# A DLRM tower with nine tables selected by one-hot products, 18 gathered, gram weights of 108 columns, and extraction and stores by tile

## The chip, the cores and the metric

The kernel runs on one core of one Trainium2 chip. The metric is the device time of one execution in microseconds (us). The median of three runs of the kernel before is 449.35 us (447.72 to 449.56).

## The reference

For 2048 samples it looks up one row of 128 floats in each of 27 tables (ids differ per sample and table), takes all dot products between the 27 rows of a sample, keeps the 351 pairs f > g, and puts them between two copies of a given row of 128 (`bottom`). That goes through a two-layer MLP and a last projection. All in float32.

```python
e = stack([tbl_f[ids[:, f]] for f in range(27)], axis=1)   # 2048 x 27 x 128
x = einsum('bfd,bgd->bfg', e, e).reshape(B, 27*27)[:, TRIL_IDX]
h = concatenate([bottom, x, bottom], axis=1)               # 2048 x 607
h = maximum(h @ W_top1 + b_top1, 0)                        # 607 x 512
h = maximum(h @ W_top2 + b_top2, 0)                        # 512 x 256
y = h @ W_top3                                             # 256 x 1
```

Eight tables have 1000 rows, eleven 1250, seven 12500 and one 125000.

## The kernel before, in words

**Tiling.** The batch is cut into 16 tiles of 128 samples; two tiles make a half (256 samples), two halves a round. The first round is written out, the other three are a loop of every engine (`rounds`, L195), and a `last` part follows.

**Two ways to a table row.** The eight tables of 1000 rows lie in SBUF, each split in a high and a low part of type fp32r (`tab_hi`, `tab_lo`) and in eight chunks of 125 rows. VectorE compares the ids with a chunk's row numbers (`onehots`, L438: a one-hot of 125 x 512, two tables of 256 samples side by side, in a ring of four), and TensorE multiplies high and low part by it (`select`, L313), which gives the rows transposed, dimension by sample. The other 19 tables are gathered by GpSimd with one indirect DMA per table and tile (L281) into four tile slots (`emb`). A slot is filled anew for the next round when TensorE has transposed it (`rows`, L326; `rows_ready`), and for that VectorE copies the next ids (`ids_now`, L495). ScalarE copies both kinds from PSUM into `embT` (L548 for selected, L557 for gathered rows), whose layout is sample by 32 feature places, the last five of them zero.

**Gram products** (`products`, L339). Four samples (a quad) at a time: the weights are the four samples' 32 places, 128 columns, and the moving side their 26 first features, 104 columns. Each float32 product shows as two records, 64 per tile. The quad's four own blocks lie on the diagonal. Eight quads are a span; two spans fit PSUM. VectorE and ScalarE take spans in turn and copy the four diagonal blocks of 32 x 208 into `inter` (`extract`, L412).

**Through DRAM and back.** When a half is extracted, SyncE stores `inter` (L239), waits for it, and loads the 351 pair rows as 28 pieces of consecutive pairs (packs, L214) into `packed`, pair by sample. ScalarE and VectorE split them in high and low (L537, L470). The MLP of a half (`top`: layer 1 L366 to L368, 48 products; layer 2 L377, 16 records; layer 3 L383, 4 records; ReLUs on ScalarE L571) runs at the end of the next half, after its gram products; `bottom_rows` (L348) transposes the `bottom` rows for it. SyncE stores the result `y` (L245). After the last half GpSimd issues nine of the packs.

**Order of a half on TensorE:** selection of 8 tables (128 products), 38 transposes, products of tile 1, bottom rows, products of tile 2, MLP of the half before. PSUM has four banks (`work`) for all but the products, taken in a ring; ScalarE frees them (`copied`). TensorE takes its turn by counting semaphores, in an order fixed by hand.

## Time and profile before

| | before |
|---|---|
| median of three runs | 449.35 us |
| the profiled execution | 447.36 us |
| its span, first to last instruction | 445.3 us |
| TensorE busy (matmuls) | 382.9 us, 86% |
| GpSimd busy | 313.7 us, 70% |
| VectorE, ScalarE busy | 202.0 and 188.7 us |
| mean granted TensorE clock | 0.95 |
| DMA | 46.43 MB, 32824 packets |

The span is split by engine; an engine's busy time leaves out waits and the issue of DMAs by SyncE and ScalarE. GpSimd's gathers count as busy while it makes their descriptors. Matmul records overlap, so the distance from one start to the next (the pitch) says more than the mean duration. The granted clock is 1.00 at TensorE's upper level (2.4 GHz) and 0.50 at the lower (1.2 GHz).

### The profile page before, as it was taken

How to read it: one execution, taken by the hardware profiler on the slowest of the kernel's cores; microseconds unless marked ns; L12 is line 12 of the kernel's file. 1: busy time of each engine (PE TensorE's matmuls, PEld its weight loads, DVE VectorE, ACT ScalarE, POOL GpSimd, SP SyncE). 2: the span in 40 equal slices, each digit the busy share in tenths (PEclk: the TensorE clock that was granted, in tenths of full speed). 3: DMA queues.
4: the chain of work that ended last, by engine and by line, in shares of the span. 5: the costliest groups of instructions: out<-in, count | busy, mean ns of one | idle time of the engine just before them, and what ended most of it. 6: DMA issues, size and time to landing. Idle time of an engine off the chain costs nothing.

```text
span 445.3 us, 8707 instructions
## 1 busy us (share of the span) xinstructions
PE 382.9 (86%) x2912; PEld 354.6 (80%) x2912; DVE 202.0 (45%) x454; ACT 188.7 (42%) x345; POOL 313.7 (70%) x320
## 2 busy tenths in 40 slices
PE   0676269964999989997999999997999799998988
PEld 0674169963998989896998889896989699897976
DVE  2895015940426734390517533482509233582500
ACT  2328113345332564238332563347432843247432
POOL 5888777777777777777777777777777777772050
PEclk9998559995899999998999999999999989999999
DMA  8777111442132322424142413333142313222030
GB/s 242 208 209 232 54 53 55 141 139 85 53 133 72 126 91 79 127 72 149 50 137 71 157 55 122 78 78 137 53 148 73 141 53 130 78 83 96 10 100 2
DMA packets 32824, 46.43 MB, mean 104 GB/s; under 512 B 21516, under 2 KB 24138, under 8 KB 31652
## 3 DMA queue, kind: packets, MB, share of 16 engines
q0 software_dynamic: 10096, 20.06, 15.9%
q1 hardware_dynamic: 19280, 15.94, 11.6%
q10 hardware_dynamic: 3428, 10.16, 6.4%
q8 instruction: 12, 0.20, 0.2%
q14 instruction: 8, 0.07, 0.0%
HBM read 39.31 MB, written 6.82 MB: 104 GB/s over the span
## 4 chain that ended last, share of the span: by engine, by line
POOL 68%; issue 21%; PE 8%; DMA 1%; POOLq 0%; ACT 0%; DVE 0%; DVEq 0%; ACTq 0%
POOL emb L281 68%; PE gram L339 3%; PE work L377 2%; PE work L366 1%; PE work L368 1%; PE work L367 1%; DMA ids_all<-in_ids 1%; DMA emb<-in_tbl,ids_now 1%; PE work L383 1%; PE work L348 0%; PE work L326 0%; POOLq L199 0%; DVE x_lo L477 0%; ACT botT L563 0%; ACT bot L574 0%
## 5 line engine op out<-in xcount | busy, mean ns | idle before, releaser
L281 POOL DMA_INDIRECT emb<-in_tbl,ids_now x228 | 225.8, 990 | 69.5 <-issue 69.5
L438 DVE TENSOR_SCALAR onehot<-ids_bc,row_idf 125x512 fp32r<-125x512 int32 x260 | 125.6, 526 | 67.5 <-PE work L313 66.6
L313 PE MATMUL work<-onehot,tab_hi 125*128 125x256 f32 x512 | 126.1, 288 | 18.1 <-DVE onehot L438 17.8
L313 PE MATMUL work<-onehot,tab_lo 125*128 125x256 f32 x512 | 124.9, 285 | 0.0
L339 PE MATMUL gram<-embT 128*128 128x104 f32 x1024 | 124.3, 284 | 0.0
L339 PEld LDWEIGHTS gram<-embT 128*128 128x128 f32 x1024 | 123.3, 201 | 0.3
L313 PEld LDWEIGHTS work<-onehot,tab_hi 125*128 125x128 f32 x512 | 99.5, 194 | 21.4 <-issue 16.8
L313 PEld LDWEIGHTS work<-onehot,tab_lo 125*128 125x128 f32 x512 | 99.6, 194 | 0.0
L281 POOL DMA_INDIRECT emb<-in_tbl,ids_all x76 | 81.3, 1070 | 25.7 <-issue 22.9
L326 PE MATMUL work<-ident,emb 128*128 128x128 f32 x304 | 50.4, 301 | 40.6 <-DMA emb<-in_tbl,ids_all 21.9
L326 PEld LDWEIGHTS work<-ident,emb 128*128 128x128 f32 x304 | 35.1, 150 | 54.5 <-DMA emb<-in_tbl,ids_all 24.9
L557 ACT COPY embT<-work 128x512 f32<-128x512 f32 (+1 forms) x80 | 69.4, 1025 | 19.8 <-PE work L326 19.8
L412 ACT COPY inter<-gram 32x208 f32<-32x208 f32 x128 | 41.4, 324 | 76.7 <-PE gram L339 75.5
L412 DVE COPY inter<-gram 32x208 f32<-32x208 f32 x128 | 47.4, 370 | 55.7 <-PE gram L339 54.4
L548 ACT COPY embT<-work 128x512 f32<-128x512 f32 x32 | 34.9, 1108 | 79.1 <-PE work L313 79.1
L571 ACT ACTIVATE h<-work,b 128x256 f32<-128x256 f32 x48 | 20.2, 473 | 46.4 <-PE work L368 26.4
L495 DVE COPY ids_now<-ids_all 128x19 int32 (+1 forms) x16 | 3.1, 197 | 78.8 <-PE work L326 78.8
L366 PE MATMUL work<-x_hi,w_hi 128*128 128x256 f32 (+1 forms) x128 | 36.9, 288 | 1.4 <-DVE x_lo L477 1.4
L368 PE MATMUL work<-x_hi,w_lo 128*128 128x256 f32 (+1 forms) x128 | 36.2, 283 | 0.0
L367 PE MATMUL work<-x_lo,w_hi 128*128 128x256 f32 (+1 forms) x128 | 36.2, 283 | 0.0
L377 PE MATMUL work<-h,w 128*128 128x256 f32 x128 | 28.9, 379 | 0.0
L377 PEld LDWEIGHTS work<-h,w 128*128 128x128 f32 x128 | 23.7, 190 | 2.9
(36 smaller groups left out, 151.6 us busy)
## 6 DMA issues: line engine op xcount, KB each, us to landing
ids_bc<-in_sel_ids ACTq DMA_DIRECT2D x8, 1024.0 KB, 4.9
grams<-inter SPq DMA_DIRECT2D x8, 832.0 KB, 3.8
emb<-in_tbl,ids_now POOLq DMA_INDIRECT x228, 2.5
inter<-in_tbl SPq DMA_DIRECT2D x3, 448.0 KB
packed<-in_tbl SPq DMA_DIRECT2D x3, 448.0 KB
emb<-in_tbl,ids_all POOLq DMA_INDIRECT x76, 2.5
ids_bc<-in_sel_ids SPq DMA_DIRECT2D x1, 1024.0 KB, 5.4
bot<-in_bottom SPq DMA_DIRECT2D x8, 128.0 KB, 2.2
```

The source lines that it names most:

```text
L281: pool.indirect_dma_start(out=emb[:, t, f, :], out_offset=None, in_=gather_tables[f], in_offset=bass.IndirectOffsetOnAxis(ap=idx[:, t, f:f ...
L313: mm = nc.tensor.matmul(out[:, cols], part[0:K, PAIR * j + i, c, :], onehot[0:K, at % OH_RING, cols], start=(c == 0 and i == 0 and part is ...
L326: last = nc.tensor.transpose(out[:, j * P:(j + 1) * P], emb[:, t, f, :], ident[:, :])
L339: last = nc.tensor.matmul(gram[:, n % 2, j, 0:QUADS * NG], four.rearrange("d s f -> d (s f)"), four[:, :, 0:NG], start=True, stop=True)
L366: nc.tensor.matmul(out, w1_hi[0:k, c, cols], x_hi[0:k, c, :], start=(n == 0), stop=False)
L367: nc.tensor.matmul(out, w1_hi[0:k, c, cols], x_lo[0:k, c, :], start=False, stop=False)
L368: last = nc.tensor.matmul(out, w1_lo[0:k, c, cols], x_hi[0:k, c, :], start=False, stop=(n == CH))
L377: last = nc.tensor.matmul(out, w2[:, c, m * P:(m + 1) * P], h1[:, c, :], start=(c == 0), stop=(c == M1 - 1))
L412: last = copy(inter[own, :, at:at + SPAN], gram[own, n % 2, :, s * NG:(s + 1) * NG].rearrange("f j g -> f g j"))
L438: nc.vector.tensor_scalar(onehot[0:K, at % OH_RING, :], ids_bc[0:K, PAIR * j:PAIR * (j + 1), :].rearrange("p i n -> p (i n)"), row_idf[0:K ...
L548: nc.scalar.copy(embT[:, :, :, f:f + PAIR].rearrange("d i b f -> d f (i b)"), work[:, (HALF_BANK[h] + j) % BANKS, :].rearrange("d (f b) -> ...
L557: nc.scalar.copy(embT[:, i, :, f:f + k].rearrange("d b f -> d f b"), work[:, (HALF_BANK[h] + ROWS_AT[i] + g) % BANKS, 0:k * P].rearrange(" ...
```

## The change

- **Nine tables selected, 18 gathered.** A table of 1250 rows joins, in ten chunks of 125. Selected tables are taken in fours: a one-hot covers four tables (1024 columns), for the ninth alone 256; the ring has three. 26 one-hots per half (8, 8 and 10) in place of 32.
- **Unrolled halves.** No loop registers: all eight halves are written out. Three tile slots for gathered rows instead of four, each group of rows freed on its own; ids are read from `ids_all`, so the copies into `ids_now` go. The gathered groups are of 3, 4, 3, 4 and 4 tables.
- **Gram weights of 108 columns.** `embT` has 27 places per sample, so four samples are 108 columns; the moving side stays 104.
- **One extraction per span.** ScalarE copies the whole 108 x 832 block of a span; VectorE extracts nothing. In return VectorE copies every second group of gathered rows into `embT` (`rows_out`).
- **Stores by tile.** The four diagonal blocks are picked by four DMAs per tile; 28 packs per tile, of 32 samples per quad part in place of 64, so 56 packs and eight stores per half.
- **Order on TensorE:** selection, rows and products of the first tile, layer 1 of the half before, bottom rows, rows of the second tile, layer 2, two spans, layer 3, two spans. So the MLP of a half no longer follows its successor's products.
- **y is stored on ScalarE's queue**, and the load of the next `ids_bc` moves from ScalarE's queue to SyncE's. The last tile's packs are spread over SyncE, ScalarE and GpSimd (10, 9, 9).
- Start: ids of two tiles are loaded ahead of the rest; the three staging places of tables all lie in `inter`; the layer 1 weights are loaded by SyncE after the first split.

The core of the diff (lines removed are mostly left out, they stand in the kernel above):

```diff
-HALF = ROUND // 2
+HALF = 2 * P
-GROUP = BANK // P
-PAIR = BANK // HALF
+BANKS = 4
+SELECTED = 9
-SELECTED = 8
-OH_RING = 4
+RING = 3
+TILE_SLOTS = 3
...
+        def load_packs(eng, t, packs, loaded):
             for f, g, n, c, k in packs:
-                eng.dma_start(packed[k:k + n, par, c, :].rearrange("k (s n) -> k s n", s=QUADS),
-                              src[:, f, g:g + n, :].rearrange("s k n -> k s n")).then_inc(packs_pool[c] if pool else packs_loaded[par][c], 16)
-
...
+            def store(t):
+                sp.wait_ge(extracted, (t + 1) * GRAMS)
+                for q in range(QUADS):
+                    sp.dma_start(grams[t, q, 1:NF, :, :], inter[q * NF + 1:(q + 1) * NF, q * NG:(q + 1) * NG, :]).then_inc(stored, 16)
+                sp.wait_ge(stored, 16 * QUADS * (t + 1))
+            for h in range(HALVES):
+                if h + 1 < HALVES:
+                    sp.wait_ge(onehot_ready, (h + 1) * NOH)
+                    sp.dma_start(ids_bc[:, :, :], sel_ids[h + 1].to_broadcast([P, NSEL, HALF])).then_inc(ids_bc_loaded, 16)
+                store(2 * h)
+                if h:
+                    sp.wait_ge(packed_split, CH * h)
+                load_packs(sp, 2 * h, PACKS, packs_loaded)
+                if h + 1 < HALVES:
+                    is_filled(sp, "bottom", h)
+                    sp.dma_start(bot[:, :, :], bottom_v[h + 1]).then_inc(bot_loaded, 16)
+                store(2 * h + 1)
+                load_packs(sp, 2 * h + 1, PACKS if h + 1 < HALVES else PACKS[0::3], packs_loaded)
+            sp.wait_ge(y_stored, 16 * HALVES)
...
+            pool.wait_ge(ids_loaded[0], 16)
+            for t in range(TILES):
+                if t == 2:
+                    pool.wait_ge(ids_loaded[1], 16)
+                for g, features in enumerate(GROUPS):
+                    if t >= TILE_SLOTS:
+                        is_filled(pool, "rows", t - TILE_SLOTS, g)
+                    for f in features:
+                        pool.indirect_dma_start(
+                            out=emb[:, t % TILE_SLOTS, f, :], out_offset=None, in_=gather_tables[f],
+                            in_offset=bass.IndirectOffsetOnAxis(ap=ids_all[:, t, f:f + 1].bitcast(U32), axis=0),
+                        ).then_inc(gathered[t % TILE_SLOTS][g], 16)
+            pool.wait_ge(packed_split, CH * (HALVES - 1))
+            pool.wait_ge(stored, 16 * QUADS * TILES)
+            load_packs(pool, TILES - 1, PACKS[2::3], packs_pool)
...
+            def take_bank(*key):
+                b, n = use[key]
+                if n:
+                    pe.wait_ge(freed[b], n)
+                return work[:, b, :]
+            def select(h, j):
+                four, k, chunks = FOURS[j]
+                banks = [take_bank("select", h, j, b) for b in range(-(-len(four) // 2))]
+                for c in range(chunks):
+                    at = h * NOH + ONEHOTS.index((j, c))
+                    pe.wait_ge(onehot_ready, at + 1)
+                    for i, f in enumerate(four):
+                        if h == 0 and c == 0:
+                            pe.wait_ge(table_lo, TABLE_ORDER.index(f) + 1)
+                        out = banks[i // 2][:, i % 2 * HALF:(i % 2 + 1) * HALF]
                         for part in (tab_hi, tab_lo):
+                            mm = nc.tensor.matmul(out, part[0:k, CHUNK_AT[f] + c, :], onehot[0:k, at % RING, i * HALF:(i + 1) * HALF],
+                                                  start=(c == 0 and i % 2 == 0 and part is tab_hi),
+                                                  stop=(c == chunks - 1 and part is tab_lo), skip_group_check=True)
                     mm.then_inc(onehot_used, 1)
...
+            def products(t, us):
+                for b, n in enumerate(upto["rows", t, NGR - 1]):
+                    pe.wait_ge(freed[b], n)
+                for u in us:
+                    n = t * GRAMS + u
+                    if n >= 2:
+                        pe.wait_ge(extracted, n - 1)
+                    for q in range(SPAN):
+                        a = (u * SPAN + q) * QUADS
+                        four = embT[:, t % 2, a:a + QUADS, :]
+                        last = nc.tensor.matmul(gram[0:ROWS, n % 2, q, 0:COLS], four.rearrange("d s f -> d (s f)"),
                                                 four[:, :, 0:NG], start=True, stop=True)
                     last.then_inc(grammed, 1)
...
+            for h in range(HALVES):
+                for j in range(len(FOURS)):
+                    select(h, j)
+                rows(2 * h)
+                products(2 * h, range(GRAMS))
+                if h:
+                    mlp1(h - 1)
+                bottom_rows(h)
+                rows(2 * h + 1)
+                if h:
+                    mlp2(h - 1)
+                products(2 * h + 1, range(2))
+                if h:
+                    mlp3(h - 1)
+                products(2 * h + 1, range(2, GRAMS))
+            mlp1(HALVES - 1)
+            mlp2(HALVES - 1)
+            mlp3(HALVES - 1)
+        def rows_out(eng, copy, t, g):
+            f, k = GROUPS[g][0], len(GROUPS[g])
+            is_filled(eng, "rows", t, g)
+            copy(embT[:, t % 2, :, f:f + k],
+                 bank("rows", t, g)[:, 0:k * P].rearrange("d (f n) -> d n f", n=P)).then_inc(freeing("rows", t, g), 1)
...
+            def one_hot(h, n):
+                j, c = ONEHOTS[n]
+                four, k, chunks = FOURS[j]
+                at = h * NOH + n
+                if n == 0:
+                    dve.wait_ge(ids_bc_loaded, 16 * (h + 1))
+                if at >= RING:
+                    dve.wait_ge(onehot_used, at - RING + 1)
+                nc.vector.tensor_scalar(onehot[0:k, at % RING, 0:len(four) * HALF],
+                                        ids_bc[0:k, four[0]:four[-1] + 1, :].rearrange("p i n -> p (i n)"),
+                                        row_idf[0:k, ROW_AT[chunks] + c:ROW_AT[chunks] + c + 1], None, ALU.is_equal).then_inc(onehot_ready, 1)
...
+                for n in range(NOH):
+                    if h == 0 and ONEHOTS[n][1] == 0:
+                        for _ in FOURS[ONEHOTS[n][0]][0]:
+                            split_table(tables)
+                            tables += 1
+                    one_hot(h, n)
+                for g in range(1, NGR, 2):
+                    rows_out(dve, nc.vector.tensor_copy, 2 * h, g)
+                if h:
+                    split_packed(h - 1)
+                else:
+                    split_w1_bottom()
+                    split_w1()
+                split_bottom(h)
+                for g in range(1, NGR, 2):
+                    rows_out(dve, nc.vector.tensor_copy, 2 * h + 1, g)
+            split_packed(HALVES - 1)
...
+            def select_out(h, j):
+                four, k, chunks = FOURS[j]
+                act.wait_ge(onehot_used, h * NOH + max(x for x, one in enumerate(ONEHOTS) if one[0] == j) + 1)
+                for b in range(-(-len(four) // 2)):
+                    two = four[2 * b:2 * b + 2]
+                    f, n = NGA + two[0], len(two)
+                    nc.scalar.copy(embT[:, :, :, f:f + n], bank("select", h, j, b)[:, 0:n * HALF].rearrange("d (f i p) -> d i p f", f=n, p=P)
+                                   ).then_inc(freeing("select", h, j, b), 1)
+            def extract(t, u):
+                n = t * GRAMS + u
+                act.wait_ge(grammed, n + 1)
+                if t:
+                    act.wait_ge(stored, 16 * QUADS * t)
+                nc.scalar.copy(inter[0:ROWS, :, u * SPAN:(u + 1) * SPAN],
+                               gram[0:ROWS, n % 2, :, 0:COLS].rearrange("f q g -> f g q")).then_inc(extracted, 1)
...
+            def result(h):
+                is_filled(act, "mlp3", h, 0)
+                if h:
+                    act.wait_ge(y_stored, 16 * h)
+                nc.scalar.copy(y[:, :], bank("mlp3", h, 0)[0:1, 0:HALF]).then_inc(freeing("mlp3", h, 0), 1)
+                is_freed(act, "mlp3", h, 0)
+                act.dma_start(out_v[h], y[:, :].rearrange("o (t s b) -> o t s b", t=2, s=QUADS)).then_inc(y_stored, 16)
+            for h in range(HALVES):
+                if h:
+                    act.wait_ge(grammed, 2 * h * GRAMS)
+                for j in range(len(FOURS)):
+                    select_out(h, j)
+                for g in range(0, NGR, 2):
+                    rows_out(act, nc.scalar.copy, 2 * h, g)
+                extract(2 * h, 0)
+                if h:
+                    round_packed(h - 1)
+                for u in range(1, GRAMS):
+                    extract(2 * h, u)
+                if h:
+                    relu1(h - 1)
+                round_bottom(h)
+                for g in range(0, NGR, 2):
+                    rows_out(act, nc.scalar.copy, 2 * h + 1, g)
+                if h:
+                    relu2(h - 1)
+                for u in range(GRAMS):
+                    extract(2 * h + 1, u)
+                    if h and u == 1:
+                        result(h - 1)
+            last = HALVES - 1
+            act.wait_ge(packed_split, CH * last)
+            act.wait_ge(stored, 16 * QUADS * TILES)
+            load_packs(act, TILES - 1, PACKS[1::3], packs_loaded)
+            round_packed(last)
+            relu1(last)
```

## Rows read from the trace of the kernel before

**Rows 1.** The page: busy shares, engines of the last chain, a DMA issue (us to landing)

```profile
PE 382.9 (86%) x2912; PEld 354.6 (80%) x2912; DVE 202.0 (45%) x454; ACT 188.7 (42%) x345; POOL 313.7 (70%) x320
...
POOL 68%; issue 21%; PE 8%; DMA 1%; POOLq 0%; ACT 0%; DVE 0%; DVEq 0%; ACTq 0%
...
emb<-in_tbl,ids_now POOLq DMA_INDIRECT x228, 2.5
```

**Rows 2.** L281: duration in ns (min/median/max), first and last start us

```profile
L281 POOL DMA_INDIRECT emb<-in_tbl,ids_now x228: 940/944/1272, 108.7 to 402.8; - x114
```

**Rows 3.** Windows of one half, cut where TensorE's stages begin: us, busy (x instructions)

```profile
235.72:251.15 15.43, 15.43 (x129) 15.43 (x129) 14.65 (x31) 4.42 (x7) 12.18 (x11) 1.00 0.26 70
251.15:258.32 7.17, 5.49 (x40) 4.02 (x39) 0.21 (x1) 6.97 (x9) 5.34 (x7) 1.00 0.56 196
258.32:272.97 14.65, 14.65 (x132) 14.56 (x131) 8.00 (x21) 6.95 (x18) 10.99 (x13) 1.00 0.18 52
272.97:283.51 10.54, 10.50 (x71) 8.86 (x69) 0.49 (x1) 3.82 (x10) 8.10 (x9) 1.00 0.46 150
```

**Rows 4.** Timeline of GpSimd (start us, us): gathers 36 and 72

```profile
55.65 0.94 POOL L281 DMA_INDIRECT emb<-in_tbl,ids_all  x1 [0.30 <-issue]
...
102.49 0.94 POOL L281 DMA_INDIRECT emb<-in_tbl,ids_all  x1 [0.30 <-issue]
```

**Rows 5.** Timeline of VectorE: eight one-hots of the first phase

```profile
25.88 3.30 DVE L438 TENSOR_SCALAR onehot<-ids_bc,row_idf 125x512 fp32r<-125x512 int32 x8
```

**Rows 6.** L428 and L470, VectorE's splits, ns min/median/max

```profile
L428 DVE TENSOR_TENSOR tab_lo<-inter,tab_hi x3: 1215/1218/1226, 10.0 to 29.1; 125x1024 fp32r<-125x1024 f32 x3
...
L470 DVE TENSOR_TENSOR x_lo<-packed,x_hi x24: 402/410/426, 92.2 to 434.8; 128x256 fp32r<-128x256 f32 x16, 95x256 fp32r<-95x256 f32 x8
```

**Rows 7.** Timeline of TensorE: start us, us from first to last end, instructions

```profile
110.86 2.55 PE L339 MATMUL gram<-embT 128*128 128x104 f32 x11
...
113.72 1.95 PE L339 MATMUL gram<-embT 128*128 128x104 f32 x16
...
251.15 1.98 PE L326 MATMUL work<-ident,emb 128*128 128x128 f32 x16
...
278.81 3.62 PE L377 MATMUL work<-h,w 128*128 128x256 f32 x16
```

**Rows 8.** L557, L412, L562 and L571 on ScalarE, ns min/median/max

```profile
L557 ACT COPY embT<-work x80: 819/1066/1122, 38.6 to 407.4; 128x512 f32<-128x512 f32 x64, 128x384 f32<-128x384 f32 x16
...
L412 ACT COPY inter<-gram x128: 322/323/327, 67.2 to 421.6; 32x208 f32<-32x208 f32 x128
...
L562 ACT CAST x_hi<-work x8: 372/372/373, 120.8 to 431.4; 128x256 fp32r<-128x256 f32 x8
...
L571 ACT ACTIVATE h<-work,b x48: 467/474/477, 131.6 to 442.2; 128x256 f32<-128x256 f32 x48
```

**Rows 9.** L383: the weight load of one column, ns min/median/max

```profile
L383 PEld LDWEIGHTS work<-h,w x32: 79/80/82, 136.0 to 442.7; 128*1 128x1 f32 x32
```

**Rows 10.** Timeline of SyncE's queue: 28 packs with constant addresses

```profile
83.05 12.23 SPq L214 DMA_DIRECT2D packed<-grams  x28
```

**Rows 11.** SyncE's stores (L239) first, then GpSimd's packs (L214): landing

```profile
DMA to landing us min/median/max: 3.4/3.8/4.0
...
DMA to landing us min/median/max: 2.1/2.3/3.4
```

**Rows 12.** Waits: us in total, times, longest

```profile
PE work L326 <- DMA emb<-in_tbl,ids_all: 21.9, 8, 4.0
```

**Rows 13.** Timeline of GpSimd: its nine packs after the last half

```profile
426.12 5.71 POOL L214 DMA_DIRECT2D packed<-grams  x9 [22.38 <-PE work L368]
```

**Rows 14.** Windows: a stretch in which TensorE waited, with its granted clock (PEclk)

```profile
100.00:110.60 10.60, 4.54 (x19) 3.00 (x18) 0.00 (x0) 5.61 (x7) 8.16 (x9) 0.50 0.30 98
```

**Rows 15.** Timeline of GpSimd: gathers beside one-hots and without, start us, us

```profile
290.80 1.15 POOL L281 DMA_INDIRECT emb<-in_tbl,ids_now  x1 [0.30 <-issue]
...
30.30 2.08 POOL L281 DMA_INDIRECT emb<-in_tbl,ids_all  x1 [0.30 <-issue]
```

More of the change, by code:

```diff
@@ new lines, in take, with take_mlp @@
+    def take(*key):
+        n = use["next"] = use.get("next", -1) + 1
+        use[key] = (n % BANKS, used[n % BANKS])
+        used[n % BANKS] += 1
+        if key[0] != "select":
+            fill[key] = len(fill) + 1
+        upto[key] = list(used)
+    def take_mlp(h, *layers):
+        for layer in layers:
+            for m in range({"mlp1": 2, "mlp2": M2, "mlp3": 1}[layer]):
+                take(layer, h, m)
+    for h in range(HALVES):
+        for j, (four, _, _) in enumerate(FOURS):
+            for b in range(-(-len(four) // 2)):
+                take("select", h, j, b)
+        for g in range(NGR):
+            take("rows", 2 * h, g)
+        if h:
+            take_mlp(h - 1, "mlp1")
+        take("bottom", h)
+        for g in range(NGR):
+            take("rows", 2 * h + 1, g)
+        if h:
+            take_mlp(h - 1, "mlp2", "mlp3")
@@ L351, in top, with mlp1 @@
-            def top(half, before, at):
-                pe.wait_ge(w1_split, W1_SPLITS)
-                pe.wait_ge(copied, before + 1)
-                blocks = [work[:, (at + 1 + m) % BANKS, 0:HALF] for m in range(M1)]
+                    last = nc.tensor.transpose(out[:, b * P:(b + 1) * P], bot[:, b, :], ident[:, :])
+                last.then_inc(filled, 1)
+            def mlp1(h):
+                if h == 0:
+                    pe.wait_ge(w1_split, 3)
+                blocks = [take_bank("mlp1", h, m // 2)[:, m % 2 * HALF:(m % 2 + 1) * HALF] for m in range(M1)]
```

563 lines of the change are left out of this document (199 added, 364 removed).

## The prediction

> **What bounds the kernel now.** I read the page first: busy shares and the chain that ended last [rows 1]. TensorE is busy 86% of the span, but the chain runs for 68% through GpSimd's gathers (L281), another 21% being the pause ahead of each. The forms of L281 say why [rows 2]: gather 77 starts at 108.7 us and gather 304 at 402.8, so 227 of them take 294.1 us, 1.296 us each, and none waits for anyone. A half of the batch (256 samples, two tiles of 19 gathers) therefore costs 49.2 us on GpSimd.
>
> Then what TensorE needs for a half, stage by stage, in one where gathers hardly held it up [rows 3]: selection 15.43, transposed rows 7.17, gram products 14.65, MLP 10.54, together 47.8 us. So TensorE is only 1.4 us per half behind GpSimd. Taking gathers away pays only until TensorE's 47.8 us is the bound. Both sums have to be made anew, and the larger one decides.
>
> **GpSimd after the change.** 18 gathers per tile, 288 in all, 36 per half: 36 x 1.296 = 46.6 us. It holds three tiles' slots instead of four, so tile t+3 waits for the transposes of tile t. The second tile's transposes come some 15 us behind the first's (products 6.3, layer 1 5.8, rows 3), while its gathers take 23.3; so the first's lag their own landing by 8 us at least, and two tiles' gathers (46.6 us) lie in between. I cost the wait at nothing; the cover is 38 us. The start stays: gather 36 starts at 55.65 and gather 72 at 102.49 [rows 4], and these become the ends of tiles 1 and 3.
>
> **TensorE per half after the change**, from 47.8:
> - Ninth table: 1250 rows are 10 chunks of 125, times two parts, 20 matmuls of 256 columns at 15.43/128 = 0.1205 us, 2.4 us. Here each one-hot of 256 columns feeds only 0.24 us of TensorE. Eight one-hots of 512 columns took VectorE 3.30 us in the first phase, 0.41 each [rows 5]. Its splits cost 0.41 for 256 elements and 1.22 for 1024 [rows 6], 1.05 ns per element, by which 512 would be 0.68; a one-hot is so much quicker that two elements must go at a time. I estimate 0.15 + 0.52 ns per column: 0.28 for 256 and 0.68 for 1024. Ten at 0.28 plus a hand-over are 3.0 us: **+3.0** (bounds 2.4 and 10 x 0.41 = 4.1). For the eight tables the wide one-hot (0.68; at most 2 x 0.41) stands against eight matmuls, 0.96: TensorE stays the slower, and three are made ahead. Nothing.
> - Transposes: 36 instead of 38, at 0.114 [rows 7], 4.1 us. New waits: products of the first tile follow its rows directly, so the last copy (ScalarE, 1.07 for 512 elements [rows 8]) is bare, 1.2. The second tile's rows stand behind layer 1 of the MLP and need its banks: four ReLUs (0.47 each), the rounding (0.37) and VectorE's split (0.41) end about 2.3 us after layer 1, where the fourth group would like to start at 1.5: 0.8. Total 6.1 for 7.17: **-1.1** (bounds -2.5 if the copies write faster in their new runs of four elements, +0.5).
> - Gram weights: the 64 records of a tile sit 0.1117 us apart at the 2.4 GHz level ((1.95-0.27)/15) and 0.213 at the 1.2 GHz level ((2.55-0.42)/10) [rows 7]. 0.213 is 256 cycles: twice the 128 columns of weights. The moving side, twice 104, would be 173 ns. So the weight load sets the pitch. Loads do get shorter with fewer columns: 80 ns for one column in L383 [rows 9]. With 108 columns 0.1117 x 108/128 = 0.0942 (bounds: 0.087, the moving side, and 0.1117, nothing gained). 128 records x 0.0175: **-2.2**.
> - Extraction: one copy of 832 elements per span on ScalarE in place of four of 208 on either engine. From 0.323 for 208 and 0.372 for 256 [rows 8], about 1 ns per element, 0.96 us; TensorE needs 1.5 per span, two spans are in flight. Where three roundings of packed rows (0.37 each) stand between two extractions TensorE loses some 0.2: **+0.2**.
> - MLP: ReLUs of layer 1 now lie under the second tile's rows, those of layer 2 under its products. Bare matmuls are 48 x 0.12 + 20 x 0.216 [rows 7] = 10.1 for 10.54: **-0.4**. The result's copy and its store, now issued by ScalarE, lie between extractions with slack; nothing, and with no slack some 0.8, a copy and an issue of 0.4 each.
>
> Sum 47.8+3.0-1.1-2.2+0.2-0.4 = **47.3 us** against GpSimd's 46.6. TensorE becomes the bound, by little.
>
> **Stores by tile.** SyncE's work doubles in number: eight stores and 56 packs per half instead of one and 28. Where addresses were constants, as they all are now, 28 packs took 12.23 us, 0.437 each [rows 10]. Per tile: extraction 1.0, four issues 1.6, landing 3.4 to 3.8, packs 12.2, landing 2.3 [rows 11]: 20.8 us. The second tile's packs have until ScalarE has read the next selection out, about 24.5 us after the half's end; slack 3.7 us. Per half SyncE is busy some 37 us of 47. I cost it at nothing, but it is the thinnest cover here. Behind ScalarE's wait stand the extractions, hence TensorE.
>
> **The sum.** Half 1 still ends by gathers: 102.5 + landing 2.5 [rows 1] + last transposes 0.6 + layer 2 3.5 + products 6.3 (64 x 0.0942 + 0.24) + layer 3 0.9 = 116.3. (TensorE alone: gather 36 lands at 58.2, +0.6 +1.1 +6.3 = 66.2; selection 18.4, rows 3.2, products 6.3, layer 1 5.8, rows 2.9 lead to 102.8, where the last group comes in at 105.6.) Four tables instead of two now stand before the first one-hot, some 5 us; that is hidden while TensorE waits for gathers in this phase, 21.9 us in eight waits now [rows 12]. Six halves: 116.3 + 6 x 47.3 = 400.1, the last product. GpSimd alone would give 395.9.
>
> The tail now has one MLP but a bare chain: extraction 1.0, stores 1.2 + 3.6, packs over three queues: nine on GpSimd took 5.71 [rows 13], last landing at about 13.3; rounding, split and hand-overs 1.0; last 12 matmuls 1.4; ReLU 0.4; layer 2 3.5; ReLU and layer 3 1.0; result and store 2.5: 23.1 us. TensorE is nearly idle for 12 us of it. In the stretch 100.00 to 110.60, where it waited, the granted clock was 0.50, the lower level [rows 14]; products that began there at 110.86 were slow and those from 113.72 fast [rows 7], so it rose some 3 us after steady work resumed. I add 2.4. Span 400.1 + 25.5 = 425.6, against 445.3. The profiled execution took 447.36, 2.06 more than its span; so 427.7, 19.7 less. The median of the runs is 2.0 above the profiled one, 449.35; less 19.7 is **429.5**.
>
> **Rivals.**
> - *The 108 columns give nothing* (a load of 108 costs what 128 cost; that part of the change doesn't do what it says). The ratio of both clocks speaks against, that no load between 1 and 128 columns is in the trace speaks for. 128 x 0.0175 x 6 + 1.1 = +14.5: 444. Chance 0.12.
> - *Wide one-hots hold GpSimd up.* While one-hots run, gathers take 1.15 and sit 1.455 apart instead of 0.94 and 1.25 (the pause is 0.30 either way); one of 2.08 stands in the first phase [rows 4, 15]. If one-hots of 1024 columns bring every sixth of the twelve gathers beside them to that, 0.9 more, it is 1.8 per half, GpSimd at 48.4, time +1.1 x 6: 436. Against it: total one-hot time per half stays near 13.5 us (16 x 0.68 + 10 x 0.28 for 32 x 0.41), now with gaps. Chance 0.12. The Trainium skill, "SBUF — State Buffer", section "SBUF: two separate sides", says that during a two-port operation of VectorE GpSimd cannot write descriptors; by that rule longer instructions mean longer single stalls.
> - *More bare waits on banks and ScalarE than I see*, one more copy per tile: +1.2 per half, 437. Chance 0.10.
> - *The other side: packs land late.* If a pack of 128-byte pieces costs more than 0.437, SyncE's two series per half no longer fit. At 0.6 (GpSimd's own pace is 0.63) a series takes 16.8; the first one ends 3.6 us into the next half, and the second tile's packs land at 28 where ScalarE wants them at 24.5: +3.5 per half, +21, break-even at 450. At 0.65, 455. Against it: number and row count of packs per series are as before, only each piece is halved. Chance 0.08. The Trainium skill, "DMA: Bandwidth & Descriptors", section "Specifications", says that below 512 bytes the engines read, modify and write; pieces here become 128 bytes and twice as many, and by that rule the engines' work on packs doubles, which is what could push a pack's price past 0.437.
>
> **How the numbers follow.** Forecast 0.58, rivals 0.12, 0.12, 0.10, 0.08. A measurement here tells some 0.5% (2.2 us) from no change. All but the last are faster: 0.88; same 0.04 and slower 0.08 share the last and the doubled-up cases. The range takes in the gram rival above and, below, copies at the quick bound (-1.4 x 6) with little else: 419 to 445.
>
> **What would show it.** Right: gram records 0.094 apart at 2.4 GHz; gathers again 1.25 to 1.46 apart up to about 382 us; a half of some 47 us on TensorE; last gram product near 400; no wait of ScalarE for packs before the last half; lower clock in the tail. Wrong: gram pitch above 0.105, gathers over 1.33 on average, ScalarE or TensorE waiting each half behind packs, or waits at the fourth group of rows of over 1 us.

## The result, and the profile after

The kernel after takes 439.94 us (median of 10 runs, 437.06 to 441.76) beside 448.86 of the kernel before in the same series, that is, measured together on one chip (10 runs, 447.47 to 450.21): ratio 0.9796, 95% interval 0.9768 to 0.9824. It is 8.9 us faster, clear of no change; the forecast was 19.7. The profiled execution took 441.89 us with a span of 440.0, so the sum of the prediction (span 425.6) stands against 440.0. Of the four runs of e1_narrow below, the profiled one (435.13 us) fell in a slower state, so its time is the median of the other three, while its trace is of that run.

The page of the kernel after, its parts for busy time, the chain that ended last, and the costliest groups:

```profile
span 440.0 us, 7833 instructions
PE 381.6 (87%) x3056; PEld 360.1 (82%) x3056; DVE 169.6 (39%) x290; ACT 152.2 (35%) x250; POOL 318.1 (72%) x304
...
POOL 41%; PE 31%; issue 13%; DMA 6%; DVE 3%; SPq 3%; ACT 2%; ACTq 1%
...
L278 POOL DMA_INDIRECT emb<-in_tbl,ids_all x288 | 311.7, 1082 | 88.9 <-issue 85.3
...
L432 DVE TENSOR_SCALAR onehot<-ids_bc,row_idf 125x1024 fp32r<-125x1024 int32 (+1 forms) x208 | 120.9, 605 | 104.8 <-PE work L306 103.1
```

The prediction made TensorE the bound. The chain still runs through the gathers (L278 now), 41% and most of the 13% of issue pauses [rows 1 had 68% and 21%]. There are 16 gathers fewer, and the mean of one has risen from 1010 to 1082 ns. Gather 72 starts at 103.78 us and the last one at 401.06: 216 of them take 297.3 us, 1.376 each, where the kernel before had 1.2945 over the same stretch. That is 49.5 us per half (36 gathers) instead of the 46.6 of the prediction.

Where they are longer, in GpSimd's timeline, and beside it VectorE's, of the kernel after:

```profile
217.98 0.94 POOL L278 DMA_INDIRECT emb<-in_tbl,ids_all  x1 [0.30 <-issue]
219.23 1.07 POOL L278 DMA_INDIRECT emb<-in_tbl,ids_all  x1 [0.30 <-issue]
220.61 1.61 POOL L278 DMA_INDIRECT emb<-in_tbl,ids_all  x1 [0.30 <-issue]
222.53 1.61 POOL L278 DMA_INDIRECT emb<-in_tbl,ids_all  x1 [0.30 <-issue]
...
230.21 1.61 POOL L278 DMA_INDIRECT emb<-in_tbl,ids_all  x1 [0.30 <-issue]
```

```profile
219.43 0.76 DVE L432 TENSOR_SCALAR onehot<-ids_bc,row_idf 125x1024 fp32r<-125x1024 int32 x1 [9.39 <-PE work L306]
220.39 0.76 DVE L432 TENSOR_SCALAR onehot<-ids_bc,row_idf 125x1024 fp32r<-125x1024 int32 x1 [0.20 <-PE work L306]
221.35 0.76 DVE L432 TENSOR_SCALAR onehot<-ids_bc,row_idf 125x1024 fp32r<-125x1024 int32 x1 [0.20 <-PE work L306]
...
229.99 0.76 DVE L432 TENSOR_SCALAR onehot<-ids_bc,row_idf 125x1024 fp32r<-125x1024 int32 x1 [0.20 <-PE work L306]
```

Ahead of the wide one-hots a gather takes 0.94 and the next starts 1.25 later. Beside them it takes 1.61, and the starts lie 1.92 apart, which is twice the 0.96 between one-hots: one gather for every two one-hots. Six of 1.6 us stand in each of the last six halves.

What that does to TensorE, in its timeline of the kernel after, at the end of a half that begins at 266.00 and ends at 317.37:

```profile
301.32 0.63 PE L317 MATMUL work<-ident,emb 128*128 128x128 f32 x4 [0.20 <-DVE x_lo L461]
304.60 0.86 PE L317 MATMUL work<-ident,emb 128*128 128x128 f32 x4 [2.65 <-DMA emb<-in_tbl,ids_all]
305.25 5.13 PE L371 MATMUL work<-h,w 128*128 128x256 f32 x16
310.23 3.20 PE L331 MATMUL gram<-embT 128*108 128x104 f32 x32
```

TensorE waits 2.65 us for the last gathers, the granted clock behind the wait is 0.70 (305.25 to 310.30), and the 16 products of layer 2 take 5.13 where they take 3.62 in the halves before. The six halves from 124.34 on took 46.9, 46.9, 47.8, 51.4, 47.8 and 51.2 us: TensorE first uses up the lead that GpSimd has, then waits over 2 us in two of them. The last gram product ends at 416.6 (forecast 400.1), 15.5 us after the last gather starts.

### The profile page after: what moved, and what is told of

Same layout as the page of the kernel before. It is cut to its first block, busy times and chain, and to the rows that moved or that the text cites. A ratio compares the mean times of both kernels' runs of the same rounds, so it can differ in the third digit from the quotient of the medians.

```text
span 440.0 us, 7833 instructions
## 1 busy us (share of the span) xinstructions
PE 381.6 (87%) x3056; PEld 360.1 (82%) x3056; DVE 169.6 (39%) x290; ACT 152.2 (35%) x250; POOL 318.1 (72%) x304
## 2 busy tenths in 40 slices
DMA packets 46713, 44.96 MB, mean 102 GB/s; under 512 B 35024, under 2 KB 37643, under 8 KB 45654
## 4 chain that ended last, share of the span: by engine, by line
POOL 41%; PE 31%; issue 13%; DMA 6%; DVE 3%; SPq 3%; ACT 2%; ACTq 1%
POOL emb L278 41%; PE work L306 13%; PE gram L331 7%; PE work L371 4%; DMA inter<-in_tbl 3%; PE work L317 2%; SPq L230 2%; DMA emb<-in_tbl,ids_all 2%; PE work L356 1%; PE work L358 1%; PE work L357 1%; DMA h<-in_W_top 1%; DVE tab_lo L420 1%; ACTq L219 1%; PE work L379 1%
## 5 line engine op out<-in xcount | busy, mean ns | idle before, releaser
L278 POOL DMA_INDIRECT emb<-in_tbl,ids_all x288 | 311.7, 1082 | 88.9 <-issue 85.3
L306 PE MATMUL work<-onehot,tab_hi 125*128 125x256 f32 x592 | 152.4, 296 | 29.5 <-DVE onehot L432 29.5
L432 DVE TENSOR_SCALAR onehot<-ids_bc,row_idf 125x1024 fp32r<-125x1024 int32 (+1 forms) x208 | 120.9, 605 | 104.8 <-PE work L306 103.1
L306 PE MATMUL work<-onehot,tab_lo 125*128 125x256 f32 x592 | 148.8, 288 | 0.0
L331 PEld LDWEIGHTS gram<-embT 128*108 128x108 f32 x1024 | 101.1, 177 | 13.4 <-issue 8.9
L331 PE MATMUL gram<-embT 128*108 128x104 f32 x1024 | 103.6, 261 | 7.8 <-ACT embT L406 6.0
L512 ACT COPY inter<-gram 108x832 f32<-108x832 f32 x64 | 54.5, 851 | 57.4 <-PE gram L331 54.1
L504 ACT COPY embT<-work 128x512 f32<-128x512 f32 (+1 forms) x40 | 29.0, 789 | 112.2 <-PE work L306 110.3
L317 PEld LDWEIGHTS work<-ident,emb 128*128 128x128 f32 x288 | 32.4, 144 | 15.5 <-issue 8.1
L406 ACT COPY embT<-work 128x384 f32<-128x384 f32 (+1 forms) x48 | 28.7, 602 | 19.6 <-PE work L317 19.4
L356 PEld LDWEIGHTS work<-x_hi,w_hi 128*128 128x128 f32 (+1 forms) x128 | 25.9, 202 | 7.3 <-DVE x_lo L457 7.3
L406 DVE COPY embT<-work 128x512 f32<-128x512 f32 x32 | 22.0, 689 | 13.6 <-PE work L317 13.1
```

The source lines that it names most:

```text
L278: pool.indirect_dma_start(out=emb[:, t % TILE_SLOTS, f, :], out_offset=None, in_=gather_tables[f], in_offset=bass.IndirectOffsetOnAxis(ap= ...
L306: mm = nc.tensor.matmul(out, part[0:k, CHUNK_AT[f] + c, :], onehot[0:k, at % RING, i * HALF:(i + 1) * HALF], start=(c == 0 and i % 2 == 0 ...
L317: last = nc.tensor.transpose(out[:, j * P:(j + 1) * P], emb[:, t % TILE_SLOTS, f, :], ident[:, :])
L331: last = nc.tensor.matmul(gram[0:ROWS, n % 2, q, 0:COLS], four.rearrange("d s f -> d (s f)"), four[:, :, 0:NG], start=True, stop=True)
L356: nc.tensor.matmul(out, w1_hi[0:k, c, cols], x_hi[0:k, c, :], start=(n == 0 and m % 2 == 0), stop=False, skip_group_check=True)
L406: copy(embT[:, t % 2, :, f:f + k], bank("rows", t, g)[:, 0:k * P].rearrange("d (f n) -> d n f", n=P)).then_inc(freeing("rows", t, g), 1)
```

## The experiments

All times are medians; "ratio to before" is taken against the kernel before in the same series, 448.5 to 450.3 us over the four series. The last three columns are from one trace of each kernel: mean distance of gather starts after the 72nd, start of the last gather, end of the last gram product.

| kernel | us | ratio to before | distance | last gather | last product |
|---|---|---|---|---|---|
| before | 448.86 | 1 | 1.2945 | 402.80 | 420.6 |
| after | 439.94 | 0.9796 [0.9768, 0.9824] | 1.376 | 401.06 | 416.6 |
| e1_narrow | 430.24 | 0.9582 [0.9527, 0.9637] | 1.304 | 381.97 | 409.8 |
| e2_oneport | 468.61 (one run) | | 1.470 | 430.22 | 444.2 |
| e3_start | 441.33 | 0.9845 [0.9799, 0.9890] | 1.378 | 401.36 | 415.4 |
| e4_narrow_start | 426.51 | 0.9530 [0.9480, 0.9580] | 1.303 | 382.34 | 400.5 |
| e5_tiny | 426.80 | 0.9502 [0.9456, 0.9547] | 1.251 | 370.18 | 400.1 |
| e6_w128 | 440.99 | 0.9802 [0.9762, 0.9843] | 1.314 | 385.45 | 419.5 |
| e7_one_read | 431.40 (one run) | | 1.251 | 369.80 | 405.8 |
| e8_warm | 427.22 | 0.9506 [0.9466, 0.9546] | 1.305 | 382.40 | 402.8 |
| e9_y_sync | 428.36 | 0.9537 [0.9476, 0.9599] | 1.305 | 381.94 | 399.8 |
| e10_ids | 423.72 | 0.9419 [0.9370, 0.9469] | 1.308 | 384.36 | 398.4 |
| e12_again (e4 anew) | 427.11 | 0.9491 [0.9441, 0.9541] | 1.306 | 383.89 | 401.7 |
| e13_before_tiny | 437.56 | 0.9739 [0.9691, 0.9787] | 1.252 | 391.25 | 410.7 |

### Is it the width of the one-hots?

**e1_narrow**: the kernel after, each one-hot instruction cut in two, with the same contents and the same ring.

```diff
-                nc.vector.tensor_scalar(onehot[..., 0:len(four) * HALF], <ids of four>, ...)
+                for a in range(0, len(four), 2):
+                    two = four[a:a + 2]
+                    last = nc.vector.tensor_scalar(onehot[..., a * HALF:(a + len(two)) * HALF], <ids of two>, ...)
```

> The changed kernel, but each one-hot of 1024 columns is written by two instructions of 512; same ring, same semaphore. Theory A (GpSimd's descriptor making is held up by the length of a single one-hot instruction): gathers beside one-hots fall from 1.61 to about 1.15 us, the mean distance of gathers from 1.376 to about 1.30, the last gather starts near 385 in place of 401, TensorE becomes the bound (half 1 ends at 124.5 as before, then 6 x 47), last gram product near 406.5, span near 430, time near 432. Rival B (it is VectorE's total time in one-hots, which rises from 0.76 to about 0.87 per 0.96 us): gathers stay at 1.6 or get longer, time 440 or more. Rival C (gathers are slowed by the doubled number of DMA packets): gathers stay at 1.6 beside the selection, time 440.

430.24 us, 9.7 below the kernel after. VectorE has more to do, and GpSimd less: the gathers beside one-hots are back at 0.94 to 1.29, the last one starts 19 us earlier. That settles two rivals: the total time of one-hots rises here, and the doubled packets of the stores by tile are all still there.

**e5_tiny**: from the second half on the one-hots write two columns only (the rest of a one-hot keeps what the first half left there).

```diff
-                nc.vector.tensor_scalar(onehot[..., 0:len(four) * HALF], <ids of four>, ...)
+                cols = len(four) * HALF if h == 0 else 2
+                nc.vector.tensor_scalar(onehot[..., 0:cols], <ids of four>[:, 0:cols], ...)
```

> The changed kernel, but from the second half on each one-hot instruction writes 2 columns instead of 1024 or 256, so that VectorE hardly touches SBUF during the selection; the one-hots keep what the first half left, the selected rows are wrong. Theory A (single one-hot instructions hold GpSimd up, and that alone separates the changed kernel from its forecast): gathers 0.94 everywhere, distance 1.25 to 1.26 after half 0, last gather near 375; TensorE is the bound as with the narrow one-hots, last gram product near 406, time near 431, no better than with the narrow one-hots. Rival C (something else slows the gathers): last gather still after 390.

With next to no one-hot time nearly every gather takes 0.94 and the distance is 1.251, 45.0 us per half. The last gather comes 30.9 us earlier, the time falls by 13.1 only: TensorE's halves then set the end. The 431 of the expectation was too high by 4: TensorE's halves take 46.7, and in this trace half 1 begins at 73.1 us, not at the 77.1 of the kernel after, although the first half's code is the same. How much single executions differ in the start is taken up at e3.

**e13_before_tiny** does the same to the kernel before:

> The kernel before, but from the second half on each one-hot instruction writes 2 columns instead of 512; the selected rows are wrong. Theory (the 1.296 us between gathers that the forecast carried over was already made of held-up gathers, 1.15 beside one-hots, 0.94 elsewhere): all gathers 0.94, distance 1.25, last gather near 392 instead of 403; GpSimd then needs 47.5 us per half and TensorE 47.8, time 439 to 441. Rival (the kernel before was bound by both equally, or gathers are slowed by something else there): 447 or more.

The 512-column one-hots cost the gathers of the kernel before 0.043 us each (1.2945 against 1.2516), 1.6 us per half of 38. The wide ones cost 0.125 each, 4.5 us per half of 36. So the hold-up was there before the change and in the distance that I carried over; the change made it 2.9 us per half larger. This kernel takes 437.56 us where 439 to 441 were expected.

### What in a VectorE instruction holds a gather up?

**e2_oneport**: the compare as a `tensor_tensor`, the row number as a broadcast second operand from SBUF. One element at a time, hence no second pair of elements; but two operands are read.

```diff
-                nc.vector.tensor_scalar(onehot, ids, row_idf[...], None, ALU.is_equal)
+                nc.vector.tensor_tensor(onehot, ids, row_idf[...].to_broadcast([k, len(four) * HALF]), ALU.is_equal)
```

> The changed kernel, but a one-hot is a compare of two tensors (ids against the row number spread over the columns) and so takes one element at a time, as VectorE's splits do: about 1.22 us for 1024 columns in place of 0.76. VectorE then sets the pace of the selection, 16 x 1.2 + 10 x 0.42 = 24 us per half instead of 18.7. Theory A, in the form that only the two-at-a-time form of the instruction shuts GpSimd out: gathers take 0.94 everywhere, distance 1.25, although VectorE is busier than ever; last gather near 374 if nothing else holds it, time about 440 + 6 x 5 - 10 = 460, set by TensorE waiting for one-hots. Rival B (VectorE's busy time as such): gathers beside one-hots take 1.6 or more.

My expectation fell: no gather was freed, and the time is 468.61 where 460 was said. The instruction takes 1.215 us, and the gathers beside it, in GpSimd's timeline of this kernel:

```profile
185.45 1.97 POOL L278 DMA_INDIRECT emb<-in_tbl,ids_all  x1 [0.30 <-issue]
187.72 1.96 POOL L278 DMA_INDIRECT emb<-in_tbl,ids_all  x1 [0.30 <-issue]
```

So an instruction that reads two tensors holds gathers up as well, and longer, as it is longer. The gathers' starts lie 2.27 apart, again twice the distance of VectorE's instructions (nine in 10.31 us). The trace of before had a sign of this: its gather of 2.08 at 30.30 [rows 15], which the prediction counts as one beside one-hots, spent its first 1.2 us beside a split with two operands. VectorE's timeline of the kernel before:

```profile
29.10 1.22 DVE L428 TENSOR_TENSOR tab_lo<-inter,tab_hi 125x1024 fp32r<-125x1024 f32 x1
30.25 1.23 DVE L428 TENSOR_TENSOR tab_lo<-packed,tab_hi 125x1024 fp32r<-125x1024 f32 x1
```

**e7_one_read**: a long instruction that reads one tensor and (by its duration) one element at a time: from the second half on, the wide compare reads three of every four ids, 765 columns (the ids left out are not compared).

```diff
+                if h and len(four) == 4:
+                    dst = dst[:, 0:765].rearrange("p (a b) -> p a b", b=3)
+                    ids4 = ids4.rearrange("p (a b) -> p a b", b=4)[:, 0:255, 0:3]
```

> The changed kernel, but from the second half on a wide one-hot reads 255 groups of three ids and writes 765 columns in a row, so that source and destination are laid out differently and VectorE should take one element at a time, about 0.95 us; the selected rows are wrong. Theory P (only instructions that use VectorE's second read port shut GpSimd out; a compare of two tensors reads two): gathers take 0.94 beside them, distance 1.25, last gather near 375. Theory Q (any long VectorE instruction that reads SBUF does): gathers take 1.6 to 2.0 as with the wide one-hots.

VectorE's group of one-hots in this kernel (by line), its timeline in one selection, and GpSimd's gathers in the same stretch:

```profile
L437 DVE TENSOR_SCALAR onehot<-ids_bc,row_idf 125x765 fp32r<-125x765 int32 (+2 forms) x208 | 145.5, 746 | 74.5 <-PE work L306 73.1 <-DMA ids_bc<-in_sel_ids 0.3
```

```profile
219.07 12.84 DVE L437 TENSOR_SCALAR onehot<-ids_bc,row_idf 125x765 fp32r<-125x765 int32 x14 [8.62 <-PE work L306]
```

```profile
218.26 0.94 POOL L278 DMA_INDIRECT emb<-in_tbl,ids_all  x1 [0.30 <-issue]
219.51 0.94 POOL L278 DMA_INDIRECT emb<-in_tbl,ids_all  x1 [0.30 <-issue]
...
229.51 0.94 POOL L278 DMA_INDIRECT emb<-in_tbl,ids_all  x1 [0.32 <-issue]
```

VectorE works without a gap for 12.84 us, in instructions of 1.00 us, longer than the 0.76 of the kernel after, and no gather notices; from gather 72 on the longest of all takes 1.13. Neither VectorE's busy share nor the length of an instruction alone holds GpSimd up. What the two blocking kinds have in common is that they read twice as much at a time: one element of each of two tensors, or, going by the durations (0.76 us for 1024 columns against 1.00 for 765), two elements of one. The layout of the reads changed in e7 together with the pace, and the two weren't tried apart. The Trainium skill, "SBUF — State Buffer", section "SBUF: two separate sides", says that VectorE and GpSimd share one pair of ports, which a VectorE instruction holds for its whole length in a two-port mode, or with two SBUF operands against GpSimd work that reads SBUF; by that rule the `tensor_tensor` and, if its quick pace is such a mode, the wide `tensor_scalar` block the gathers, which read their ids in SBUF, and e7's compare doesn't. The three traces agree: 1.97, 1.61 and 0.94 us per gather.

### Is the rest as forecast, once that is gone?

**e3_start** and **e4_narrow_start**: half 1 begins late in the kernel after, since VectorE waits 5.8 us for layer 1's weights (DVE w_hi L448) ahead of the last rows of half 0. Here their loads go out earlier and their split stands after those rows; e3 does it to the kernel after, e4 to e1.

```diff
-            sp.wait_ge(w1_split, 1)
             for c, k in enumerate(PAIR_ROWS):
+                if c == 2:
+                    sp.wait_ge(w1_split, 1)
...
-                    split_w1()
...
+                if h == 0:
+                    split_w1()
```

> The changed kernel with an earlier end of half 0: two of the three layer 1 weight loads are issued before the wait for the first split, and their split stands behind VectorE's copies of tile 1's rows. Theory A (GpSimd's gathers set the end): half 0 ends about 5 us earlier on TensorE, but the last gather still starts at 400 to 401, and the time stays at 439 to 440. Rival D (the 8 us by which half 1 ended later than forecast were carried to the end): time 432 to 434.

> Both edits: one-hots in two instructions of 512 and the earlier end of half 0. Theory A: gathers 1.30 apart, gather 72 near 104, half 1 ends by gathers at about 118, six halves of 47 on TensorE, last gram product near 400, span near 424, time near 426, some 6 us less than with the narrow one-hots alone. Rival B or C: as without them, 440.

In e3 half 1 begins 5 us earlier, at 72.06 against 77.14, and the last gather starts at 401.36 as before: no gain where gathers are the bound. (The starts of single executions scatter by as much. In the traces of e5, e2, e7 and e1, which have the late start, half 1 begins at 73.1, 76.4, 76.6 and 80.9; with the early one, in e9, e4, e12 and e8, at 70.8, 71.5, 72.6 and 73.7.) In e4 the half before the last six ends at 118.7 and the last one at 400.5: 47.0 us each, none held up by gathers. The page of e4, its busy time, its chain and its one-hots:

```profile
PE 373.1 (88%) x3056; PEld 353.8 (84%) x3056; DVE 191.4 (45%) x418; ACT 152.3 (36%) x250; POOL 299.3 (71%) x304
...
PE 83%; ACT 5%; DMA 3%; SPq 3%; DVE 3%; issue 1%; ACTq 1%
...
L279 POOL DMA_INDIRECT emb<-in_tbl,ids_all x288 | 292.9, 1017 | 88.9 <-issue 84.5
...
L435 DVE TENSOR_SCALAR onehot<-ids_bc,row_idf 125x512 fp32r<-125x512 int32 (+1 forms) x336 | 142.7, 478 | 71.0 <-PE work L307 67.7
```

VectorE is busier by 21.8 us than in the kernel after, the kernel 13.4 us faster, and the chain is now TensorE's for 83%. e12_again, the same kernel on another chip:

> Narrow one-hots and the earlier end of half 0 once more, beside the two others on one chip: 426.5, gathers beside one-hots about 1.15 us, half 1 ended by TensorE at 118 to 119.

427.11 against 426.51 shows what a repetition is worth.

**e6_w128**: e4 with gram weights of 128 columns, which read into the next quad's places (their products are written and not used).

```diff
-                        last = nc.tensor.matmul(gram[0:ROWS, n % 2, q, 0:COLS], four..., four[:, :, 0:NG], ...)
+                        wide = ROWS if a + QUADS == P else P
+                        last = nc.tensor.matmul(gram[0:wide, n % 2, q, 0:COLS], weights, four[:, :, 0:NG], ...)
```

> Narrow one-hots and the earlier end of half 0, but the weights of a gram product are 128 columns again: the four samples' 108 and the next 20 places (the last product of a tile keeps 108); the extra result rows are not used. TensorE is the bound there, so the theory of the forecast (the weight load's columns set the pitch) expects records 0.1117 apart instead of 0.0942, 1.1 us more per tile, 14.5 us over the six and a half halves that TensorE sets: time 440 to 441 against 426.5. Rival (108 columns give nothing): 426.5.

TensorE's timeline in e6 and in e4, 32 gram records, half of a tile's:

```profile
215.23 3.71 PE L334 MATMUL gram<-embT 128*128 128x104 f32 x32
```

```profile
205.63 3.20 PE L332 MATMUL gram<-embT 128*108 128x104 f32 x32
```

A half takes 49.0 us on TensorE in e6 and 46.9 in e4, so the 108 columns save 2.0 each. The medians differ by 14.5 us from e4, and by 13.8 from e8 in the same series; some 12 of that are the last six halves. Without them this kernel, narrow one-hots and early start and all, is no faster than the kernel after (440.99 and 439.94). What they are worth in the kernel after itself, where gathers take 49.5 us per half, was not tried. The Trainium skill, "TensorE: Matmul & The Clock Gate", section "LDWEIGHTS (loading the stationary operand)", gives a load as P / 1.2 ns for P columns, an estimate of 107 and 90 ns for 128 and 108. The distance from one record to the next agrees within 5% at the upper clock level, 0.1117 us [rows 7] and (3.20 - 0.27)/31 = 0.0945.

### Smaller suspects

**e8_warm**: e4 with 36 extra gram products while the tail waits for packs, to keep the clock up.

> Narrow one-hots and the earlier end of half 0, and in the tail TensorE repeats 36 gram products (72 records, some 7 us) whose results nobody reads, while it waits for the last packs. The theory of the tail (12 us of near idleness lower the clock, and the last layer 1 then runs partly at 0.213 instead of 0.12): granted clock 1.00 to the end, the last layer 1 about 1 to 2 us shorter, time 424.5 to 425.5 against 426.5. Rival (the packs' landing sets the end of layer 1 anyway): no change.

The granted clock is 1.00 from 400 to 420 us, and no gain shows in the median (427.22 against 426.51 and, for the same kernel as e4, 427.11 in e12). TensorE's timeline in e8 and in e4, where the second and third part of layer 1 and then layer 2 begin:

```profile
411.33 0.39 PE L358 MATMUL work<-x_hi,w_hi 95*128 95x256 f32 x1 [0.30 <-DVE x_lo L468]
...
413.82 0.39 PE L358 MATMUL work<-x_hi,w_hi 128*128 128x256 f32 x1 [0.80 <-DVE x_lo L468]
...
417.59 3.69 PE L379 MATMUL work<-h,w 128*128 128x256 f32 x16 [0.30 <-ACT h L548]
```

```profile
409.10 0.58 PE L357 MATMUL work<-x_hi,w_hi 95*128 95x256 f32 x1 [7.10 <-DVE x_lo L461]
...
415.61 3.69 PE L372 MATMUL work<-h,w 128*128 128x256 f32 x16 [0.30 <-ACT h L541]
```

At the upper clock the products catch up with the packs and wait 0.80 us for them. From the last gram product (402.75) to layer 2 it is 14.8 us in e8; at the lower clock, without that wait, it is 15.1 in e4, 16.1 in the kernel after and 16.4 in e12. So the arrival of packs takes back part of what the clock gives, and what is left, 0.2 to 1.6 us in these traces, is too little for the medians to show.

**e9_y_sync**: e4 with y stored by SyncE again.

> Narrow one-hots and the earlier end of half 0, with y stored by SyncE again (behind the store of the half's second tile) instead of ScalarE. The forecast costed the place of this store at nothing: time within 1 us of 426.5. Rival (ScalarE's 0.6 us of issue between two extractions holds TensorE up in each half): 3 to 5 us less. Rival (SyncE's packs are pushed back by the wait for y and land late): 3 us more or worse.

428.36 against 427.11 of e12 in the same series, with overlapping runs (425.52 to 430.58 and 426.55 to 427.56) and halves of 46.9: the place of y's store can't be told from nothing.

**e10_ids**: e4, but of the selected tables' ids only those of the first four go ahead of their rows; the others, and the gather ids from tile 2 on, follow after the fourth table.

```diff
-                    sp.dma_start(ids_bc[:, :, :], sel_ids[0].to_broadcast([P, NSEL, HALF]))
+                    sp.dma_start(ids_bc[:, a:b, :], sel_ids[0][:, a:b, :].to_broadcast([P, b - a, HALF]))
...
+                    for lo, hi in ((0, a), (b, NSEL)):
+                        sp.dma_start(ids_bc[:, lo:hi, :], sel_ids[0][:, lo:hi, :].to_broadcast([P, hi - lo, HALF]))
```

> Narrow one-hots and the earlier end of half 0, and before the first four tables SyncE loads only the ids of these four, the other five and the rest of the gather ids after the fourth table: 0.6 MB less stands ahead of the first one-hot, some 2.5 to 3 us at the 210 GB/s of that phase. Theory (with the gathers freed, TensorE's late start is on the path): first product near 20.5 instead of 23, time 424 against 426.5. Rival (half 1 is ended by gathers, or the loads only move): 426 to 427.

TensorE's first selection product in the kernel after and in e10:

```profile
22.99 0.55 PE L306 MATMUL work<-onehot,tab_hi 125*128 125x256 f32 x1 [22.99 <-DVE onehot L432]
```

```profile
18.19 0.55 PE L312 MATMUL work<-onehot,tab_hi 125*128 125x256 f32 x1 [18.19 <-DVE onehot L445]
```

The later loads, most of all the ids of five more tables broadcast over 128 partitions, delay the first one-hot by 5 us where the expectation had 2.5 to 3; of that 3.4 reach the end (423.72 against 427.11 of e12, e4's kernel, in the same series). It is the fastest version, 5.8% below the kernel before and 3.8% below the kernel after (0.9419 / 0.9796).

## Why the prediction was right in its direction and wrong in its size

**The step that failed: "36 x 1.296 = 46.6 us" on GpSimd.** The distance of gathers was carried over from [rows 2] as if it belonged to GpSimd. It is 1.251 of its own and a hold-up by one-hots, and the change doubled the length of the instruction that holds up: 1.376, 49.5 us per half. GpSimd stayed the bound. The sum for GpSimd alone was 395.9 for the last product. Gather 72 came 1.3 later, 216 x (1.376 - 1.296) are 17.3. Of the 2.1 that are left, 1.7 lie behind the last gather, where layer 2 and the transposes ran at the lower clock, and the rest is rounding: 416.6, which is 16.5 above the forecast of 400.1 for TensorE. The tail gave 2.1 back. e4 shows the same thing from the other side: with narrow one-hots TensorE is the bound. That its last product ends at 400.5, where the sum said 400.1, is in part luck: half 1 ended 2.4 later than in the sum (118.7 against 116.3), although e4 starts earlier than the kernel after, and the six halves took 2.0 less. In e1, without the earlier start, it ends at 409.8.

**The rival that had it** was *wide one-hots hold GpSimd up* (0.12, 436). Its mechanism is what e1, e5 and e7 show. Its size was too small, 1.8 us per half where 2.9 came. It let every sixth of twelve gathers grow by 0.9; six per half grew, each by 0.46 over the 1.15 they had. The argument held against it, that total one-hot time stays near 13.5 us per half, carries nothing: e4 and e7 have more one-hot time than the kernel after (142.7 and 145.5 us in all against 120.9) and less or no hold-up.

**TensorE per half**, forecast 47.3: 46.9 in halves that no gather held up. Of its terms, the gram weights (-2.2) were nearly exact: the pitch is 0.0945 (0.0942), and e6 puts the saving at 2.0 per half. The rival (108 columns give nothing, 444) added its 14.5 us to a kernel bound by TensorE, which the kernel after was not. Selection took 18.7 (18.4), the transposed rows 5.7 (6.1): small misses that partly cancel. One-hots of 1024 columns took 0.76 (0.68) and of 256 columns 0.35 (0.28); the matmuls of a wide one, 0.96, still cover it. Extraction 0.85 (0.96). No further wait on banks or on ScalarE came, so that rival (437) fell.

**Stores by tile**: nothing, as costed. SyncE's queue in the kernel after, the 28 packs of one tile:

```profile
298.74 10.64 SPq L219 DMA_DIRECT2D packed<-grams  x28
```

0.38 per pack of 128-byte pieces, less than the 0.437 carried over, although the packets under 512 bytes rose to 35,024 of 46,713. The DMA engines' time on packs did not double either, as the prediction's last rival had it from the 512-byte rule: 10,792 packets of 256 bytes took 17.5 ns each in the kernel before and 22,118 of 128 bytes 12.9 ns each in the kernel after, 189 and 285 us in all, spread over 16 engines. ScalarE waited for packs only in the tail, so the rival of the other side (450 to 455) had no ground.

**The start**: half 1 was forecast to end at 116.3 and ended at 124.3. The 5 us for four tables ahead of the first one-hot, "hidden while TensorE waits for gathers", left out the broadcast of the ids (first product at 23.0, 13.8 in the kernel before) and the wait for layer 1's weights. In the kernel after this cost nothing, since gathers set the end (e3). Once they don't, it costs: e10 is 3.4 us faster than e12 in the same series; e4 is 3.7 below e1 in theirs, with intervals that overlap, which points the same way.

**The tail**: 23.4 us from 416.6 to 440.0, forecast 25.5, of which 2.4 were for the clock. Stretches of the kernel after with the granted clock (column PEclk):

```profile
416.40:425.00 8.60, 1.64 (x14) 1.43 (x13) 0.30 (x1) 1.26 (x2) 3.72 (x6) 0.77 0.32 57
425.00:432.00 7.00, 6.82 (x35) 6.82 (x36) 0.97 (x3) 1.10 (x3) 1.99 (x4) 0.56 0.05 6
432.00:440.00 8.00, 5.19 (x24) 3.31 (x22) 0.00 (x0) 2.59 (x7) 0.00 (x0) 1.00 0.00 0
```

The clock did fall, as said, but part of what it cost lies beside the arrival of packs: e8 leaves 0.2 to 1.6 us for the term in place of 2.4. Last, 449.35 less 19.7 is 429.65, and the 429.5 put down is a slip of no weight.

## What to carry to other kernels

A duration read from a trace belongs to its neighbours too: before carrying it over, compare the instances that stand alone with those beside another engine's work, and ask what the change does to that work. What held the gathers up was the length of a single VectorE instruction of the blocking kind, so the cure was to cut it in two, at more VectorE time and nearly 10 us less in all. And a repair pays only where the bound is: an earlier start gave nothing while gathers were it (e3), and 3.4 us once they were not (e10).

## What the runs showed of the hardware that was not expected

- A gather of 128 rows took 0.94 us alone, up to 1.29 beside one-hots of 512 columns (mostly 1.15), 1.61 beside those of 1024 and 1.97 beside a two-operand instruction of 1.215; with wide one-hots its starts kept to every second one-hot (1.92 = 2 x 0.96). Where one-hots of 512 followed each other every 0.40 us without a pause, in the first phase of the kernel before, one gather took 1.67, so short instructions alone are no guarantee.
- VectorE's compare of 765 columns took 1.00 us where 1024 columns took 0.76: reading 255 groups of three of every four ids cost it the quick pace and freed GpSimd.
- Packs whose pieces are halved to 128 bytes were issued no slower (0.38 against 0.437 us).
- What stays open is why a gather gets through after two one-hots and not after one. That gathers end 0.1 us behind the end of a one-hot was seen, how GpSimd's steps lie inside one was not.
